# Local attention in a two-layer transformer: where VectorE scales and rotates queries and keys, and when GpSimd may work beside it

## The chip, the cores and the metric

The kernel runs on one core of a Trainium2 chip (trn2). The metric is device time in microseconds of one launch, so lower is better. The core's engines are TensorE (PE in the profile, with PEld for its weight loads), VectorE (DVE), ScalarE (ACT), GpSimd (POOL) and SyncE (SP), each with its own queue of instructions; they are held to each other by semaphores only.

## The reference

The network has four sublayers, each followed by a layer norm: a causal single-head attention, a grouped attention with a mixture of experts, a 16-head attention, and a two-layer local transformer. Only the last one's attention is touched here. The input is 32 sequences of 256 tokens of width 128. In each of its two layers, per sequence (four windows of 64 tokens):

```python
h = shift_token(x)
q, k, v = split(h @ wqkv, 3)            # 8 heads of 64
q = l2norm(q) * qs ; k = l2norm(k) * ksc
q = q*cos*scale + rotate_half(q)*sin*scale
k = k*cos/scale + rotate_half(k)*sin/scale
sim  = (8*q) @ k.T over own and previous window, masked
attn = softmax(sim) ; out = attn @ v
x = x + out @ wo
```

followed by a gated feed-forward.

## The kernel before

`windowed_attention` (from line 1907) is called twice (lines 2484 and 2486), with 32 sequences each. One sequence is 256 tokens, held as 2 tiles of 128 partitions; the queries of one sequence, like its keys, are an array of 128 partitions by 16 (tile, head) pairs by 64, or 128 x 1024 in float32. Each engine runs the same hand-written software pipeline, `run_window_steps` (from line 1877): a step `s` does the front of sequence s+1 (projection, norms, rotation), the scores of s, the softmax and the weighing of s-1, and the end of s-2. The order within a step is written out per engine in a function `step`. Of the 32 steps in which a sequence's scores are made, the first has no softmax beside it and the last no front.

The parts that matter for the change:

- **ScalarE** (`take_raw`, line 2190) copies the projected queries and keys from PSUM to `raw[c]` (c is 0 for queries, 1 for keys), two copies of 128 x 512 each. Before it overwrites `raw[c]` it waits for the last sequence's rotation of that array (`q_rotated`, `k_rotated`). `square` (line 2198) squares them for the norms; `take_m` (line 2223) copies the turned maxima.
- **GpSimd** (`rotate`, line 2278) does the rotation: two products of half an array with the sine table (`times_sin`, line 2271; 128 x 512 each) into `swapped[c]`, for the queries also the product with the cosine table (`times_cos`, line 2265, 128 x 1024) into `turned[0]`, then the sum of the two (line 2287) and the signal `q_rotated` or `k_rotated`. The queries' cosine product waits on GpSimd for `q_ready` (VectorE has scaled the last sequence's queries out of the same `turned[0]`); the keys' sum waits for `k_cos_ready`. The sines wait for `raw[c]` alone.
- **VectorE** (`step`, line 2357) goes, in this order: `maximum(s-1, 1)` (second half of the row maxima, from PSUM), `split_max` (lines 2337 and 2339: the maxima as a high and a low bfloat16 part, which TensorE turns), `scale(s, 0)` and `scale(s, 1)` (line 2320, times the inverse norm), `turn_k(s+1)` (line 2266 on VectorE, the keys' cosine product), `residual(s-2)` (line 2354), two `sums` of squares (line 2302), three `normalise` (lines 2346 and 2348), `maximum(s, 0)` (first half of the maxima), and `norms(s+1)`, which is twelve small instructions of 128 x 32 (lines 2306, 2307 and the helper at 63 to 68) on the sums of squares, with a drain ahead of nearly each.
- **TensorE** (`step`, line 2094): the projections of q and k for s+1, `turn_m` (transposes of the split maxima of s-1), `turn_attn`, the turned scores in two halves with `project_out` beside them, `weigh` head by head, `turn_heads` for q and k of s, `scores(s, 0)`, the transposes of h of s+2 and `scores(s, 1)`. It waits for `m_rows_ready` ahead of `turn_m`, for `mt_copied` ahead of the second half of `turn_attn`, for `q_ready` and `y_taken` (VectorE's residual) ahead of `turn_heads` of q, for `k_ready` ahead of that of k, and for VectorE's `norm_done` ahead of `weigh` of head 6.

GpSimd's queue holds nothing else in this stage, and SyncE's holds loads of x and copies of v. There is no planner: the order of each queue is the text of its `step`.

Of the kernel before, what the change touches and what calls it, by code (L numbers as in the profile page):

```python
# [85 lines left out]
def seq(x_res, n):  # L86

    return x_res[:, bass.ds(n * (TILES * D), TILES * D)].rearrange("p (t d) -> p t d", t=TILES)
# [1807 lines left out]
def wait_count(eng, sem, count):  # L1896

    if not (isinstance(count, int) and count <= 0):
        eng.wait_ge(sem, count)
# [7 lines left out]
def windowed_attention(nc, n_seq, layer, src, dst, consts, w, ahead=()):  # L1907
# [5 lines left out]
    with ExitStack() as stack:  # L1913
# [25 lines left out]
        bank = [room.psum(f"bank{r}", [P, 512]) for r in range(2)]  # L1939
        m_turned = ps_o[1][:, :].bitcast(BF16)  # L1940
        names = ("zeroed ht_done ht_copied q_done k_done v_done q_raw k_raw v_taken q_squared k_squared "
                 "k_cos_ready q_rotated k_rotated q_ready k_ready qt_done qt_copied kt_done kt_copied "
                 "s_done max_done m_rows_ready mt_done mt_copied st_done exp_done o_done norm_done "
                 "at_done at_copied y_done y_taken summed")
        sem = {k: room.sem(k) for k in names.split()}
# [316 lines left out]
        def by_tile(a):  # L2262
            return a[:, :, :].rearrange("p (t h) d -> p t h d", t=TILES)

        def times_cos(eng, c):
            return eng.tensor_tensor(by_tile(turned[c]), by_tile(raw[c]),  # L2266
                                     cos[c][:, :, :].unsqueeze(2).broadcast_to([P, TILES, LH, LD]), ALU.mult)

        @block.gpsimd
        def _(pool):  # L2270
            def times_sin(c):
                half = [P, TILES, LH, LD // 2]
                x, b = by_tile(raw[c]), by_tile(swapped[c])
                for a, other in ((0, LD // 2), (LD // 2, 0)):
                    pool.tensor_tensor(b[:, :, :, a:a + LD // 2], x[:, :, :, other:other + LD // 2],  # L2275
                                       sin[c][:, :, a:a + LD // 2].unsqueeze(2).broadcast_to(half), ALU.mult)

            def rotate(s, c):
                pool.wait_ge(sem["qk"[c] + "_raw"], s.n * 2 + 2)
                times_sin(c)  # L2280
                if c == 0:
                    wait_count(pool, sem["q_ready"], s.n)
                    times_cos(pool, 0)
                pool.drain()
                if c == 1:
                    pool.wait_ge(sem["k_cos_ready"], s.n + 1)
                pool.tensor_tensor(turned[c][:, :, :], turned[c][:, :, :], swapped[c][:, :, :], ALU.add)\  # L2287
                    .then_inc(sem["qk"[c] + "_rotated"], 1)

            def step(s, do_scores, attend, finish, front, front2):  # L2290
                if front:
                    rotate(s + 1, 0)
                    rotate(s + 1, 1)

            pool.wait_ge(sem["zeroed"], 2)
            run_window_steps(pool, n_seq, step)

        @block.vector
        def _(dve):
            def sums(s, c):  # L2300
                dve.wait_ge(sem["qk"[c] + "_squared"], s.n + 1)
                dve.tensor_reduce(sq_sum[:, c, :], squares[c][:, :, :], AX_X, ALU.add).then_inc(sem["summed"], 1)

            def norms(s):
                dve.drain()
                dve.tensor_scalar(minus_half[:, :, :], sq_sum[:, :, :], 1e-24, -0.5, ALU.max, ALU.mult)
                dve.tensor_scalar(sq_sum[:, :, :], sq_sum[:, :, :], 1e-24, None, ALU.max)
                for part in range(4):
                    inverse_root(dve, part, sq_sum[:, :, :], minus_half[:, :, :], guess[:, :, :], inv_norm[:, :, :])

            def turn_k(s):
                dve.drain()
                dve.wait_ge(sem["k_raw"], s.n * 2 + 2)
                times_cos(dve, 1).then_inc(sem["k_cos_ready"], 1)

            def scale(s, c):
                dve.drain()
                dve.wait_ge(sem["qk"[c] + "_rotated"], s.n + 1)
                wait_count(dve, sem["qk"[c] + "t_done"], s.n * 2)
                dve.tensor_tensor(scaled[c][:, :, :], turned[c][:, :, :],  # L2320
                                  inv_norm[:, c, :].unsqueeze(2).broadcast_to([P, TILES * LH, LD]), ALU.mult)\
                   .then_inc(sem["qk"[c] + "_ready"], 1)

            def maximum(s, g):
                top = neg_top[:, :, :].rearrange("p t (g u r) -> p g r u t", u=2, r=2)
                for r in range(2):
                    dve.wait_ge(sem["s_done"], s.n * 4 + g * 2 + r + 1)
                    dve.tensor_reduce(top[:, g, r, :, :], ps_s[r][:, :].rearrange("p (u t c) -> p u t c", u=2, t=TILES),  # L2328
                                      AX_X, ALU.max, negate=True).then_inc(sem["max_done"], 1)

            def split_max(s):

                top = neg_top[:, :, :].rearrange("p t (j c) -> p t c j", c=2)
                m = m_rows[:, :, :].rearrange("p t (c r) -> p t c r", c=2)
                high, low = m[:, :, :, 0:LH // 2], m[:, :, :, HEADS // 2:HEADS // 2 + LH // 2]
                dve.drain()
                dve.tensor_copy(high, top)
                dve.drain()
                dve.tensor_tensor(low, top, high, ALU.subtract).then_inc(sem["m_rows_ready"], 1)

            def normalise(s, group):
                first, many = OUT_GROUPS[group]
                dve.wait_ge(sem["o_done"], s.n * 3 + group + 1)
                o = ps_o[group % 2][:, 0:TILES * many * VW].rearrange("p (t h c) -> p t h c", t=TILES, c=VW)
                i = inv[:, :, first:first + many]
                dve.reciprocal(i, o[:, :, :, LD])
                dve.drain()
                dve.tensor_tensor(attn[:, :, first * LD:(first + many) * LD].rearrange("p t (h d) -> p t h d", d=LD),  # L2348
                                  o[:, :, :, 0:LD], i.unsqueeze(3).broadcast_to([P, TILES, many, LD]), ALU.mult)\
                   .then_inc(sem["norm_done"], 1)  # L2350

            def residual(s):
                dve.wait_ge(sem["y_done"], s.n + 1)
                dve.tensor_tensor(seq(dst, s.n), bank[0][:, 0:S].rearrange("p (t d) -> p t d", t=TILES),  # L2354
                                  seq(src, s.n), ALU.add).then_inc(sem["y_taken"], 1)

            def step(s, do_scores, attend, finish, front, front2):
                if attend:
                    maximum(s - 1, 1)
                    split_max(s - 1)  # L2360
                if do_scores:
                    scale(s, 0)
                    scale(s, 1)
                if front:
                    turn_k(s + 1)
                if finish:
                    residual(s - 2)
                if front:
                    sums(s + 1, 0)
                    sums(s + 1, 1)  # L2370
                if attend:
                    for group in range(len(OUT_GROUPS)):
                        normalise(s - 1, group)
                if do_scores:
                    maximum(s, 0)
                if front:
                    norms(s + 1)

            for r in range(2):
                dve.memset(shifted[r][0:1, :, D // 2:D], 0.0)  # L2380
                dve.memset(v_ext[r][64:P, 0, :, :], 0.0)
                dve.memset(v_ext[r][:, 1:BLOCKS:2, :, LD:VW], 1.0)
            dve.memset(m_rows[:, :, :].bitcast(U32), 0)
            dve.drain().then_inc(sem["zeroed"], 1)
            for c in range(2):

                q = scales[:, c, :].unsqueeze(1)
                dve.tensor_tensor(cos[c][:, :, :], cos[c][:, :, :], q.broadcast_to([P, TILES, LD]), ALU.mult)
                for a, b in ((0, LD // 2), (LD // 2, 0)):
                    dve.tensor_tensor(sin[c][:, :, a:a + LD // 2], sin[c][:, :, a:a + LD // 2],  # L2390
                                      q[:, :, b:b + LD // 2].broadcast_to([P, TILES, LD // 2]), ALU.mult)
            dve.drain().then_inc(sem["zeroed"], 1)
            run_window_steps(dve, n_seq, step)


# [223 lines left out]
```

## Time and profile before

| | us |
|---|---|
| median of 3 runs (lowest, highest) | 4067.61 (4066.99, 4078.36) |
| the profiled execution's own time | 4068.39 |
| its span, first to last instruction | 4066.4 |
| busy: PE / PEld / DVE / ACT / POOL | 3269.7 / 2056.8 / 2891.4 / 1931.8 / 1705.4 |
| first windowed attention, about | 2190 to 2952 |
| second windowed attention, about | 3140 to 3880 |

The span is the profile's own clock and lies 2.0 us below the time of the same execution. A row of a timeline has the start in the span, the duration, engine, line, operation, output<-input by name and shape, how many instructions were merged, and in brackets how long the engine had been idle before and what released it.

### The profile page before, as it was taken

Reading aid. Unit: us, or ns where it says so; the run is one execution under the profiler, and the core shown is the slowest. Engines: PE = TensorE matmul, PEld = TensorE weight load, DVE = VectorE, ACT = ScalarE, POOL = GpSimd, SP = SyncE. Lnnn points to the kernel's source line nnn. Section 1 sums busy time; section 2 is a strip of 40 time slices with the busy share of each in tenths; the row PEclk is TensorE's granted clock in tenths of the full one; section 3 lists DMA queues with packets and bytes.
Section 4 is the critical chain, followed back from the end, with each engine's and each line's share of the span. In section 5 each row is a group of like instructions: output and inputs, shape, how many; then the busy total and the mean of one; then the engine's idle time right before and its main releaser. Section 6 shows DMA issues by size and latency. Waiting matters only on the chain. (4 is left out here: it accounts for less than half of the span.)

```text
span 4066.4 us, 100338 instructions
## 1 busy us (share of the span) xinstructions
PE 3269.7 (80%) x35658; PEld 2056.8 (51%) x35677; DVE 2891.4 (71%) x7309; ACT 1931.8 (48%) x3774; POOL 1705.4 (42%) x1604
## 2 busy tenths in 40 slices
PE   6688888888367578888886888888887888888878
PEld 5445454454245344444443655555544555555644
DVE  6777677675434467777775888888645888888757
ACT  4445555554033246666664555555423455555422
POOL 1233333331435433333233656565423666565534
PEclk9889999999588889999998999999988999999989
DMA  2300000000012200000000010101011100101011
GB/s 80 102 29 6 6 6 6 6 4 1 29 49 69 70 13 7 5 6 5 6 2 21 22 26 21 26 21 25 14 42 28 27 22 21 26 21 26 18 36 48
DMA packets 171519, 101.57 MB, mean 25 GB/s; under 512 B 81306, under 2 KB 154572, under 8 KB 171340
## 3 DMA queue, kind: packets, MB, share of 16 engines
q1 hardware_dynamic: 167244, 91.02, 8.7%
q0 software_dynamic: 4096, 8.40, 0.7%
q8 instruction: 84, 1.38, 0.1%
q14 instruction: 95, 0.78, 0.1%
HBM read 34.23 MB, written 20.45 MB: 13 GB/s over the span
## 5 line engine op out<-in xcount | busy, mean ns | idle before, releaser
L2275 POOL TENSOR_TENSOR win_swapped<-win_raw,win_w_sin 128x512 f32<-128x512 f32 x256 | 380.1, 1506 | 467.5 <-ACT win_raw L2195 467.5
L1996 PE MATMUL win_bank<-win_w_w_qkv,win_h_t 128*128 128x512 f32 x768 | 393.5, 636 | 3.6 <-ACT win_h_t L2188 2.0
L908 DVE TENSOR_REDUCE mha_neg_top<-mha_ps_s 128x2 f32<-128x512 f32 x512 | 341.4, 685 | 62.9 <-PE mha_ps_s L517 59.3
L717 ACT ACTIVATE mha_probs<-mha_ps_st 128x512 f32<-128x512 f32 x512 | 293.3, 600 | 180.9 <-PE mha_ps_st L523 180.9
L717 ACT ACTIVATE gqa_probs<-gqa_ps_st 128x384 f32<-128x384 f32 x512 | 251.5, 491 | 258.6 <-PE gqa_ps_st L532 255.7
L2287 POOL TENSOR_TENSOR win_turned<-win_turned,win_swapped 128x1024 f32<-128x1024 f32 x128 | 352.6, 2755 | 21.4 <-issue 10.6
L2320 DVE TENSOR_TENSOR win_scaled<-win_turned,win_inv_norm 128x1024 f32<-128x1024 f32 x128 | 289.2, 2259 | 23.2 <-issue 22.9
L2195 ACT COPY win_raw<-win_bank 128x512 f32<-128x512 f32 x256 | 149.5, 585 | 189.9 <-PE win_bank L1996 177.7
L2266 DVE TENSOR_TENSOR win_turned<-win_raw,win_w_cos 128x1024 f32<-128x1024 f32 x64 | 200.0, 3126 | 37.0 <-ACT win_raw L2195 27.1
L905 DVE TENSOR_REDUCE gqa_neg_top<-gqa_ps_s 128x1 f32<-128x128 f32 x512 | 146.4, 286 | 103.6 <-PE gqa_ps_s L528 93.5
L906 DVE TENSOR_REDUCE gqa_neg_top<-gqa_ps_s 128x1 f32<-128x256 f32 x512 | 211.6, 413 | 0.1
L513 PE MATMUL mha_ps_s<-mha_k_t,mha_q_t 64*128 64x256 bf16 x512 | 147.8, 290 | 73.2 <-DVE mha_neg_top L908 45.4
L2214 ACT COPY win_qk_t<-win_bank 128x512 f32<-128x512 f32 x256 | 138.0, 589 | 126.0 <-PE win_bank L2002 126.0
L2328 DVE TENSOR_REDUCE win_neg_top<-win_ps_s 128x4 f32<-128x512 f32 x256 | 165.1, 687 | 45.8 <-PE win_ps_s L2019 37.4
L1996 PEld LDWEIGHTS win_bank<-win_w_w_qkv,win_h_t 128*128 128x128 f32 x768 | 123.1, 192 | 144.0 <-ACT win_raw L2195 80.7
L2266 POOL TENSOR_TENSOR win_turned<-win_raw,win_w_cos 128x1024 f32<-128x1024 f32 x64 | 151.8, 2372 | 98.3 <-DVE win_scaled L2320 98.3
L2002 PE MATMUL win_bank<-net_ident,win_scaled 128*128 128x128 f32 x1024 | 142.3, 283 | 60.0 <-DVE net_x_res L2354 42.0
L2056 PEld LDWEIGHTS win_ps_o<-win_v_ext,win_probs 128*64 128x64 f32 x4096 | 141.0, 138 | 96.6 <-issue 69.1
L2230 ACT ACTIVATE win_probs<-win_ps_t 128x512 f32<-128x512 f32 x256 | 138.9, 594 | 101.9 <-PE win_ps_t L2044 101.9
L2056 PE MATMUL win_ps_o<-win_v_ext,win_probs 128*64 128x65 f32 x4096 | 176.2, 229 | 13.1 <-DVE win_attn L2348 12.2
L511 PE MATMUL gqa_ps_s<-gqa_k_t,gqa_q_t 64*128 64x128 bf16 x512 | 117.6, 230 | 84.6 <-DVE gqa_neg_top L906 72.3
L2207 ACT COPY win_v_ext<-win_bank 128x512 f32<-128x512 f32 x128 | 74.7, 586 | 197.5 <-PE win_bank L1996 109.8
(352 smaller groups left out, 9632.7 us busy)
## 6 DMA issues: line engine op xcount, KB each, us to landing
win_v_ext<-win_v_ext SPq DMA_DIRECT2D x64, 260.0 KB, 3.4
win_v_ext<-win_v_ext SPq DMA_DIRECT2D x64, 130.0 KB, 3.3
moe_rows_in<-in_const_zeros SPq DMA_DIRECT2D x20, 256.0 KB
moe_xs<-moe_rows_in SPq DMA_DIRECT2D x20, 256.0 KB, 3.0
moe_rows_out<-moe_y SPq DMA_DIRECT2D x20, 256.0 KB
sha_x_in<-in_x SPq DMA_DIRECT2D x32, 128.0 KB, 2.2
net_x_res<-in_x SPq DMA_DIRECT2D x32, 128.0 KB, 2.2
gqa_x_in<-net_x_res SPq DMA_DIRECT2D x32, 128.0 KB, 2.0
```

What stands on the lines that cost most here:

```text
L513: pe.matmul(out[:, 0:S], q[:, 0:P], k[:, :], start=True, stop=True)
L717: act.activation(probs[:, (u ^ 1) % 8, 0:n_cols], ps_st[u % 2][:, 0:n_cols], ACT.Exp, scale=scale)\
L906: last = dve.tensor_reduce(neg_top[:, 1, h:h + 1], ps_s[h % 2][:, P:3 * P], AX_X, ALU.max, negate=True)
L908: last = dve.tensor_reduce(neg_top[:, :, h:h + 1], ps_s[h % 2][:, :].rearrange("p (t c) -> p t c", t=TILES), AX_X, ALU.max, negate=True)
L1996: pe.matmul(bank[t][:, :], h_t[:, t * P:(t + 1) * P], w_qkv[:, c, :], start=True, stop=True).then_inc(sem[done], 1)
L2056: last = pe.matmul(ps_o[group % 2][rows_of(p), at:at + VW], probs[h // 4][:, h % 4, blocks_of(b, 1)], v_ext[s.slot][:, b, h, :], start=Tru ...
L2195: act.copy(raw[c][:, t * LH:(t + 1) * LH, :], bank[t][:, :].rearrange("p (h d) -> p h d", d=LD)).then_inc(sem[f"{kind}_raw"], 1)
L2266: return eng.tensor_tensor(by_tile(turned[c]), by_tile(raw[c]), cos[c][:, :, :].unsqueeze(2).broadcast_to([P, TILES, LH, LD]), ALU.mult)
L2275: pool.tensor_tensor(b[:, :, :, a:a + LD // 2], x[:, :, :, other:other + LD // 2], sin[c][:, :, a:a + LD // 2].unsqueeze(2).broadcast_to(h ...
L2287: pool.tensor_tensor(turned[c][:, :, :], turned[c][:, :, :], swapped[c][:, :, :], ALU.add)\
L2320: dve.tensor_tensor(scaled[c][:, :, :], turned[c][:, :, :], inv_norm[:, c, :].unsqueeze(2).broadcast_to([P, TILES * LH, LD]), ALU.mult)\
L2328: dve.tensor_reduce(top[:, g, r, :, :], ps_s[r][:, :].rearrange("p (u t c) -> p u t c", u=2, t=TILES), AX_X, ALU.max, negate=True).then_in ...
```

## The change

VectorE gets the queries' cosine product too, `norms` moves from the end of a step to just behind `split_max` of the next one, and GpSimd's rotation of a sequence waits for VectorE's last cosine product before its first sine. A new semaphore `q_cos_ready` is counted up, and nothing waits for it.

```diff
-                 "k_cos_ready q_rotated k_rotated q_ready k_ready qt_done qt_copied kt_done kt_copied "
+                 "q_cos_ready k_cos_ready q_rotated k_rotated q_ready k_ready qt_done qt_copied kt_done kt_copied "
...
             def rotate(s, c):
                 pool.wait_ge(sem["qk"[c] + "_raw"], s.n * 2 + 2)
+                if c == 0:
+                    pool.wait_ge(sem["k_cos_ready"], s.n + 1)
                 times_sin(c)
-                if c == 0:
-                    wait_count(pool, sem["q_ready"], s.n)
-                    times_cos(pool, 0)
                 pool.drain()
-                if c == 1:
-                    pool.wait_ge(sem["k_cos_ready"], s.n + 1)
                 pool.tensor_tensor(turned[c][:, :, :], turned[c][:, :, :], swapped[c][:, :, :], ALU.add)\
                     .then_inc(sem["qk"[c] + "_rotated"], 1)
...
-            def turn_k(s):
-                dve.drain()
-                dve.wait_ge(sem["k_raw"], s.n * 2 + 2)
-                times_cos(dve, 1).then_inc(sem["k_cos_ready"], 1)
+            def turn(s, c):
+                dve.drain()
+                dve.wait_ge(sem["qk"[c] + "_raw"], s.n * 2 + 2)
+                times_cos(dve, c).then_inc(sem["qk"[c] + "_cos_ready"], 1)
...
                 if do_scores:
+                    norms(s)
                     scale(s, 0)
                     scale(s, 1)
                 if front:
-                    turn_k(s + 1)
+                    turn(s + 1, 0)
+                    turn(s + 1, 1)
                 if finish:
                     residual(s - 2)
...
                 if do_scores:
                     maximum(s, 0)
-                if front:
-                    norms(s + 1)
```

## Rows read from the trace of the kernel before

**Rows 1.** The page, its first part: busy time of each engine over the span.
```profile
PE 3269.7 (80%) x35658; PEld 2056.8 (51%) x35677; DVE 2891.4 (71%) x7309; ACT 1931.8 (48%) x3774; POOL 1705.4 (42%) x1604
```

**Rows 2.** Windows: stretch, length, busy PE, PEld, DVE, ACT, POOL, clock, DMA share, GB/s.
```profile
2430.00:2630.00 200.00, 174.20 (x2441) 116.09 (x2441) 168.38 (x263) 104.06 (x176) 120.77 (x62) 0.99 0.11 24
```

**Rows 3.** Waits, 2450 to 2900: total us, times, longest.
```profile
PE win_ps_o L2077 <- DVE win_m_rows L2339: 30.7, 20, 1.6
```

**Rows 4.** Timeline of TensorE over one steady step.
```profile
2705.72 1.04 PE L2019 MATMUL win_ps_s<-win_qk_t 64*64 64x128 f32 x32
2706.69 3.79 PE L1996 MATMUL win_bank<-win_w_w_qkv,win_h_t 128*128 128x512 f32 x8
2712.03 0.28 PE L2077 MATMUL win_ps_o<-net_ident_bf,win_m_rows 128*128 128x128 bf16 x2 [1.54 <-DVE win_m_rows L2339]
...
2720.58 1.06 PE L2002 MATMUL win_bank<-net_ident,win_scaled 128*128 128x128 f32 x8 [0.86 <-DVE net_x_res L2354]
...
2723.48 0.45 PE L2056 MATMUL win_ps_o<-win_v_ext,win_probs 128*64 128x65 f32 x8 [0.20 <-DVE win_attn L2348]
```

**Rows 5.** Timeline of VectorE over the same step.
```profile
2703.88 1.29 DVE L2328 TENSOR_REDUCE win_neg_top<-win_ps_s 128x4 f32<-128x512 f32 x2 [0.54 <-PE win_ps_s L2019]
2705.26 0.18 DVE L2306 TENSOR_SCALAR win_minus_half<-win_sq_sum 128x32 f32<-128x32 f32 x1
...
2708.11 1.29 DVE L2328 TENSOR_REDUCE win_neg_top<-win_ps_s 128x4 f32<-128x512 f32 x2
2709.49 1.18 DVE L2337 CAST win_m_rows<-win_neg_top 128x16 bf16<-128x16 f32 x1
2710.75 1.14 DVE L2339 TENSOR_TENSOR win_m_rows<-win_neg_top,win_m_rows 128x16 bf16<-128x16 f32 x1
2712.05 1.22 DVE L2320 TENSOR_TENSOR win_scaled<-win_turned,win_inv_norm 128x1024 f32<-128x1024 f32 x1 [0.16 <-issue]
2713.43 3.36 DVE L2320 TENSOR_TENSOR win_scaled<-win_turned,win_inv_norm 128x1024 f32<-128x1024 f32 x1 [0.16 <-issue]
2716.96 3.14 DVE L2266 TENSOR_TENSOR win_turned<-win_raw,win_w_cos 128x1024 f32<-128x1024 f32 x1 [0.17 <-issue]
2720.03 0.41 DVE L2354 TENSOR_TENSOR net_x_res<-win_bank,net_x_res 128x256 f32 x1
2720.36 2.33 DVE L2302 TENSOR_REDUCE win_sq_sum<-win_squares 128x16 f32<-128x1024 f32 x2
...
2722.87 0.56 DVE L2348 TENSOR_TENSOR win_attn<-win_ps_o,win_inv 128x384 f32<-128x384 f32 x1
```

**Rows 6.** Timeline of GpSimd over the same step.
```profile
2709.38 2.48 POOL L2275 TENSOR_TENSOR win_swapped<-win_raw,win_w_sin 128x512 f32<-128x512 f32 x2 [7.11 <-ACT win_raw L2195]
2713.35 2.36 POOL L2266 TENSOR_TENSOR win_turned<-win_raw,win_w_cos 128x1024 f32<-128x1024 f32 x1 [1.50 <-DVE win_scaled L2320]
2715.85 3.17 POOL L2287 TENSOR_TENSOR win_turned<-win_turned,win_swapped 128x1024 f32<-128x1024 f32 x1
2718.97 3.50 POOL L2275 TENSOR_TENSOR win_swapped<-win_raw,win_w_sin 128x512 f32<-128x512 f32 x2
2722.67 2.35 POOL L2287 TENSOR_TENSOR win_turned<-win_turned,win_swapped 128x1024 f32<-128x1024 f32 x1 [0.20 <-issue]
```

**Rows 7.** Timeline of ScalarE in the same step: last raw copy, copy of the maxima.
```profile
2710.52 0.58 ACT L2195 COPY win_raw<-win_bank 128x512 f32<-128x512 f32 x1 [0.22 <-PE win_bank L1996]
2712.34 0.37 ACT L2225 COPY win_m_t<-win_ps_o 128x256 bf16<-128x256 bf16 x1 [1.24 <-PE win_ps_o L2077]
```

**Rows 8.** Timeline of VectorE, last sequences of the first layer: GpSimd has ended.
```profile
2910.25 1.29 DVE L2328 TENSOR_REDUCE win_neg_top<-win_ps_s 128x4 f32<-128x512 f32 x2 [0.55 <-PE win_ps_s L2019]
...
2915.86 0.17 DVE L2337 CAST win_m_rows<-win_neg_top 128x16 bf16<-128x16 f32 x1
```

**Rows 9.** Timeline of VectorE, first norms of the first layer, first and last instruction.
```profile
2202.17 0.18 DVE L2306 TENSOR_SCALAR win_minus_half<-win_sq_sum 128x32 f32<-128x32 f32 x1
...
2212.89 0.19 DVE L68 SCALAR_TENSOR_TENSOR win_inv_norm<-win_sq_sum,win_guess 128x32 f32<-128x32 f32 x1
```

## The prediction, on record before the changed kernel was built

> **What bounds the kernel now.** I read the page first: TensorE is busy 80% of the span, VectorE 71%, nothing else over half [rows 1]. That is a mean over stages, so I went to the stage that the diff touches. In 200 us of it TensorE is busy 174 and VectorE 168, at a granted clock of 0.99, the upper of its two levels, 2.4 GHz [rows 2]. Neither is full, so the question is which waits end last. From the first half of the maxima at 2703.88 to the same place nine steps on, at 2910.25 [rows 5, 8], a step takes 22.93 us.
>
> In TensorE's step three waits are for VectorE [rows 4]: 1.54 us ahead of the transposes of the split maxima, 0.86 ahead of the query heads (for the residual, which stands in VectorE's queue behind everything large), 0.20 ahead of the weighing. The first recurs: 30.7 us in 20 steps [rows 3]. Together 2.60 us. The last 0.54 us that VectorE waits for TensorE ahead of a maximum [rows 5] shows that the two hold each other in turn.
>
> Why is VectorE late? Lay its timeline over GpSimd's. The sines are two instructions in 2.48 us from 2709.38 [rows 6], so the first ends at 2710.62 and the second at 2711.86; the cast ends at 2710.67 and the subtraction at 2711.89 [rows 5]. Where GpSimd is silent the same cast takes 0.17 [rows 8]. The second scaling starts at 2713.43, GpSimd's cosine product runs to 2715.71, and the scaling ends at 2716.79: 2.28 us of waiting and 1.08 of work. The keys' cosine product starts at 2716.96, GpSimd's sum runs to 2719.02, and 1.08 us later it is done. So an instruction of one engine waits for the running one of the other and then needs its usual time. The first scaling, with GpSimd waiting, took 1.22 [rows 5]. GpSimd pays too: its sum took 3.17 where 2.35 is possible [rows 6].
>
> **The change part by part**, in offsets from the first maximum (2703.88 = 0), one steady step.
>
> *Removed from beside GpSimd.* The cast and subtraction go from 1.18 and 1.14 to 0.17 each: 1.98 saved. The second scaling goes from 3.36 to 1.22: 2.14 saved. The keys' cosine goes from 3.14 to 1.22: 1.92 saved. Sum 6.04 off VectorE's queue.
>
> *Added to VectorE.* The queries' cosine product is nowhere on VectorE in the trace before. Bounds: 1.08 (what was left of the keys' product after its wait) and 3.14 (the whole of it). I take the 1.22 of a scaling of the same shape alone, plus 0.16 for the drain ahead: 1.38.
>
> *Moved.* Norms run from 2705.26 to 2708.11 [rows 5], 2.9 us. But the second half of the scores ends at 2706.76 [rows 4], so only 1.35 us of it held up the second maximum at 2708.11; the rest lay beside TensorE. Behind the split all 2.9 stand in front of the scalings. The cover that it loses costs 2.9 of VectorE's time, the 1.35 comes back.
>
> *The new VectorE step.* First maximum 0 to 1.29; wait for the scores, second maximum 2.94 to 4.23; cast at 4.32, subtraction done at 4.8; norms 4.85 to 7.75; scalings at 7.95 and 9.33; queries' cosine 10.7, keys' 12.1 to 13.3. Raw queries and keys are there: the last copy ends at 2711.10, offset 7.2 [rows 7]. Then the residual (0.41) to 13.7, the sums (2.33) to 15.9, the first normalising (0.8 with its reciprocal) to 16.7. Before, the keys' cosine ended at 16.2.
>
> *GpSimd.* It loses 2.36 (the queries' cosine) and starts at 13.3: sines 2.48, gap 0.20, sum 2.35, the same again, 10.1 in all, done at 23.4. Queued behind its new wait are both arrays' rotations, and for those wait ScalarE's raw copies and VectorE's scalings of the next step. In a step of 20.6 the raw copy of the keys is due at 5.8 + 20.6 = 26.4 and the cast at 24.9, so 3.0 and 1.5 us are left. Beside GpSimd's new stretch VectorE does the residual, sums, normalisings and maxima; before, the residual (0.41), the sums (2.33) and the normalising (0.56) ran beside GpSimd's sines and sum from 2718.97 to 2725.02 [rows 5, 6] with no wait in them. I cost that at nothing. The queues of SyncE and all transfers keep their order.
>
> *TensorE.* The maxima are ready at 4.8; its projections end at 2710.48, offset 6.6 [rows 4]. The wait of 1.54 goes. What is late next: ScalarE is still in its raw copies until 7.2, so the copy of the turned maxima (0.37) ends at 7.7 and not 0.37 behind the transposes. TensorE needs it for the second tile of the attention transposes, which it would reach at 7.4. I put 0.35 of new waiting there: net 1.19. The query heads then come due at 14.7; the residual is done at 13.7, so the 0.86 goes, with 1.0 us to spare. Head 6 comes due at 17.4, the normalising is done at 16.7: the 0.20 goes, 0.7 to spare. Saved per step: 1.19 + 0.86 + 0.20 = **2.25 us**, a step of 20.6 or 20.7. From then on TensorE's own work sets the step.
>
> *How many.* 30 of the 32 steps of each layer have front, scores and softmax: 60 x 2.25 = 135 us. *The edges.* In the first steps GpSimd works beside the norms, which then take 2202.17 to 2213.08, 10.9 us in place of 2.9 [rows 9]. After the change it starts later, by the keys' cosine, but has 4.8 us less to do there (its 2.36, and the 2.48 of the next queries' sines, which now wait), and scalings and cosines behind it stand alone (4.1 less, 1.4 more). I take 4.5 a layer, between 0 and 7. In the last step without a front the maxima come 1.35 earlier: 1.5, between 0 and 3. Sum 12 for both layers.
>
> Sum against the profiled execution: its span of 4066.4 and 2.0 around it, 4068.4, which is 0.8 above the median of the runs. 4068.4 - 135 - 12 = **3921 us**.
>
> Bounds: the wait for ScalarE is between 0 and 0.7 (the whole of its lateness, as the transposes of one tile may or may not cover it), 21 us either way; the edges between 0 and 20; if both cosines cost 0.6 more than the scaling, 0.2 a step comes through the slack of 1.0, 12 us. The case itself: 3890 to 3955.
>
> **The rivals.**
>
> *Less (about 3985).* GpSimd's stretch ends late and meets the cast and the subtraction again: 2.0 us, of which 1.0 is slack at the residual, so 1.0 a step, 60 us. It decides if GpSimd ends over 1.5 us later than I reckon. For: its durations are the least certain. Against: it loses an instruction, and nothing of VectorE's two-input work stands in its way. Chance 0.14.
>
> *More (about 3880).* The step sheds also the wait for ScalarE and the edges give their most: 21 + 10 and some clock. For: the clock was 0.99 and not 1.00. Chance 0.08.
>
> *Slower (about 4350).* The norms in their new place fall under GpSimd's rotation and cost 10.9 rather than 2.9 [rows 9]. Then the residual is 8.0 late, 7.0 over its slack, each step is 27.6, 60 x 4.7 = 282 more. Point of decision: GpSimd must still be at work at 25.4 for the first of them, and until 33 for all. Against: the loop limits itself; from one start of GpSimd to the next there are 10.1 of its own work, one scaling and two cosines (4.1), which is 14.2, so it catches up unless its work doubles. For: the first steps do show it. I put unknown waits of the new order here too. Chance 0.08.
>
> *No change (4068).* TensorE has more busy time than VectorE [rows 2]; if the 2.60 us of waits stood only where TensorE would idle anyway, as for ScalarE's copies or the exponentials, they would come back under another name, all of them. Against: the copies of the maxima and the exponentials follow TensorE's own transposes, and move with them. The Trainium skill, page Perfetto Trace Analysis, section Identifying the Most-Contended Engine, says to optimise first the engine with the highest occupancy; by that rule this change, which works on the second, would leave the time. By the waits, the idle part of the first is what VectorE can give back. Chance 0.04.
>
> **How the numbers follow.** The main case has 0.66. Main, less and more are all over 0.3% faster (about what a measurement of this kernel can tell from no change, 12 us): 0.88. No change 0.04, slower 0.08. The range 3885 to 3985 holds the main case and half or more of less and more; outside lie about 0.2.
>
> **What would show it right or wrong.** Cast and subtraction at 0.17 and both scalings and cosines near 1.22 in steady steps; norms at 2.9 behind the split; GpSimd's first sine behind the keys' cosine, its rotation in 10.1 without a gap; TensorE's wait for the split maxima gone and a small one for ScalarE's copy in its place; a step of 20.6. Wrong: cosines near 3, norms over 3 in steady steps, the residual still named before the query heads, or a lower granted clock.

## The result and the profile after

The changed kernel takes 3907.05 us (median of 4 runs, 3904.83 to 3910.21) against 4067.3 for the kernel before on the same chip: a ratio of 0.9601, 95% interval 0.9583 to 0.9619, or 160 us less. The forecast was 3921 with a range of 3885 to 3985. The profiled execution spans 3908.4 us, 158.0 less than before.

| busy us | before | after |
|---|---|---|
| PE | 3269.7 | 3243.0 |
| DVE | 2891.4 | 2616.4 |
| POOL | 1705.4 | 1443.3 |

VectorE does one large product more in each of 64 sequences, and its busy time falls by 275 us. That is how waiting for another engine's running instruction looks in a profile: it is counted as busy. The windows view after, with the columns of [rows 2]:

```profile
2430.00:2630.00 200.00, 192.06 (x2756) 130.60 (x2752) 143.41 (x306) 115.15 (x197) 93.61 (x59) 1.00 0.12 27
```

TensorE now works 192 of 200 us (174 before), VectorE 143 (168 before), and the granted clock is 1.00, the level of 2.4 GHz, throughout.

The timeline of VectorE after, one steady step from the first maximum, as in [rows 5]:

```profile
2611.00 1.29 DVE L2325 TENSOR_REDUCE win_neg_top<-win_ps_s 128x4 f32<-128x512 f32 x2 [0.54 <-PE win_ps_s L2019]
2613.95 1.29 DVE L2325 TENSOR_REDUCE win_neg_top<-win_ps_s 128x4 f32<-128x512 f32 x2 [1.66 <-PE win_ps_s L2019]
2615.33 0.17 DVE L2334 CAST win_m_rows<-win_neg_top 128x16 bf16<-128x16 f32 x1
2615.70 0.17 DVE L2336 TENSOR_TENSOR win_m_rows<-win_neg_top,win_m_rows 128x16 bf16<-128x16 f32 x1 [0.19 <-issue]
2615.96 0.18 DVE L2303 TENSOR_SCALAR win_minus_half<-win_sq_sum 128x32 f32<-128x32 f32 x1
...
2619.03 1.22 DVE L2317 TENSOR_TENSOR win_scaled<-win_turned,win_inv_norm 128x1024 f32<-128x1024 f32 x1
2620.42 1.23 DVE L2317 TENSOR_TENSOR win_scaled<-win_turned,win_inv_norm 128x1024 f32<-128x1024 f32 x1 [0.16 <-issue]
2621.82 2.54 DVE L2266 TENSOR_TENSOR win_turned<-win_raw,win_w_cos 128x1024 f32<-128x1024 f32 x2 [0.17 <-issue]
2624.28 0.42 DVE L2351 TENSOR_TENSOR net_x_res<-win_bank,net_x_res 128x256 f32 x1
2624.61 2.33 DVE L2299 TENSOR_REDUCE win_sq_sum<-win_squares 128x16 f32<-128x1024 f32 x2
...
2631.26 1.29 DVE L2325 TENSOR_REDUCE win_neg_top<-win_ps_s 128x4 f32<-128x512 f32 x2 [0.55 <-PE win_ps_s L2019]
```

Cast and subtraction cost 0.17 (1.18 and 1.14 before), each scaling 1.22 (the second was 3.36), the two cosine products 2.54 together (one was 3.14). The step is 2631.26 - 2611.00 = 20.26 us; the next one is 20.43, and the two alternate. Before, mostly 22.46 and 23.19 alternated from cast to cast. In the mean 22.83 became 20.35.

GpSimd and TensorE in the same step:

```profile
2604.00 2.52 POOL L2275 TENSOR_TENSOR win_swapped<-win_raw,win_w_sin 128x512 f32<-128x512 f32 x2 [10.27 <-DVE win_turned L2266]
...
2611.61 2.35 POOL L2284 TENSOR_TENSOR win_turned<-win_turned,win_swapped 128x1024 f32<-128x1024 f32 x1
2624.44 2.52 POOL L2275 TENSOR_TENSOR win_swapped<-win_raw,win_w_sin 128x512 f32<-128x512 f32 x2 [10.47 <-DVE win_turned L2266]
```

```profile
2613.82 3.78 PE L1996 MATMUL win_bank<-win_w_w_qkv,win_h_t 128*128 128x512 f32 x8
2617.44 0.28 PE L2077 MATMUL win_ps_o<-net_ident_bf,win_m_rows 128*128 128x128 bf16 x2
2617.56 0.63 PE L2063 MATMUL win_bank<-net_ident,win_attn 128*128 128x128 f32 x4
2618.60 0.63 PE L2063 MATMUL win_bank<-net_ident,win_attn 128*128 128x128 f32 x4 [0.41 <-ACT win_raw L2195]
...
2625.43 1.09 PE L2002 MATMUL win_bank<-net_ident,win_scaled 128*128 128x128 f32 x8
```

GpSimd waits over 10 us for VectorE's cosine and costs nothing by it: its stretch of 9.96 us (2604.00 to 2613.96) ends 1.4 us ahead of the next cast. The three waits of [rows 4] are gone. In their place stands the small one for ScalarE, 0.41 in this step.

### The profile page after: what moved, and what is told of

It is laid out like the page before. It is cut to its first block and busy times, and to the rows that moved or that the text cites. A ratio compares the mean times of both kernels' runs of the same rounds, so it can differ in the third digit from the quotient of the medians.

```text
span 3908.4 us, 100430 instructions
## 1 busy us (share of the span) xinstructions
PE 3243.0 (83%) x35677; PEld 2048.4 (52%) x35677; DVE 2616.4 (67%) x7373; ACT 1920.5 (49%) x3774; POOL 1443.3 (37%) x1540
## 5 line engine op out<-in xcount | busy, mean ns | idle before, releaser
L2275 POOL TENSOR_TENSOR win_swapped<-win_raw,win_w_sin 128x512 f32<-128x512 f32 x256 | 321.1, 1277 | 682.5 <-DVE win_turned L2266 682.5
L2284 POOL TENSOR_TENSOR win_turned<-win_turned,win_swapped 128x1024 f32<-128x1024 f32 x128 | 301.7, 2357 | 18.2
L2266 DVE TENSOR_TENSOR win_turned<-win_raw,win_w_cos 128x1024 f32<-128x1024 f32 x128 | 156.8, 1225 | 40.2 <-ACT win_raw L2195 24.6
L2317 DVE TENSOR_TENSOR win_scaled<-win_turned,win_inv_norm 128x1024 f32<-128x1024 f32 x128 | 156.9, 1225 | 21.9 <-issue 16.4
L2068 PE MATMUL win_bank<-win_w_w_out,win_attn_t 128*128 128x128 f32 x1024 | 149.6, 291 | 7.4 <-ACT win_attn_t L2220 1.5
L548 PE MATMUL mha_ps_pv<-mha_probs,mha_v_ext 128*32 128x256 f32 x2048 | 152.8, 421 | 1.2 <-ACT mha_probs L717 1.2
```

Of the source, the lines that this page charges most:

```text
L548: last = pe.matmul(out, v_ext[s.slot][:, t, vhead(h), :], p, start=t == 0, stop=t == 1)
L2068: last = pe.matmul(bank[0][:, t * D:(t + 1) * D], attn_t[:, c, t * P:(t + 1) * P], w_out[:, c, :], start=c == 0, stop=c == INNER // P - 1)
L2317: dve.tensor_tensor(scaled[c][:, :, :], turned[c][:, :, :], inv_norm[:, c, :].unsqueeze(2).broadcast_to([P, TILES * LH, LD]), ALU.mult)\
```

## The experiments

Two theories were set against each other. **A:** an instruction of VectorE and one of GpSimd wait for each other, which made VectorE late; kept apart, TensorE's own work sets the step. **B:** the gain is of GpSimd's shorter work and VectorE's order, not of the wait.

The change has three parts: the wait ahead of the sines (W), the queries' cosine on VectorE (Q), the norms behind the split (N). All eight combinations were run. In each, the mean step is taken from the starts of the casts. The runs were made on several chips, on which the kernel before took 4066.6 to 4071.8 us; each ratio below is to the kernel before on the same chip.

| parts | run | median us | step us |
|---|---|---|---|
| none | before | 4067 | 22.83 |
| W | e1_wait_only | 3983 | 21.30 |
| Q | e3_queries_only | 4039 | 22.30 |
| N | e2_norms_only | 4237 | 25.60 |
| W, N | e5_no_queries_move | 3912 | 20.35 |
| W, Q | e6_no_norms_move | 3918 | 20.35 |
| Q, N | e7_no_wait | 4214 | 25.4 (23.95 to 26.5) |
| W, Q, N | after | 3907 | 20.35 |

The wait is in every combination that is over 1% faster. Alone it leaves 0.95 us a step to be had, and either of the other two parts beside it brings the step to 20.35.

**The wait alone** (from before):

```diff
                 pool.wait_ge(sem["qk"[c] + "_raw"], s.n * 2 + 2)
+                if c == 0:
+                    pool.wait_ge(sem["k_cos_ready"], s.n + 1)
                 times_sin(c)
...
-                if c == 1:
-                    pool.wait_ge(sem["k_cos_ready"], s.n + 1)
```

> From the kernel before, one edit: GpSimd's sines of the queries wait for VectorE's cosine product of the keys; the queries' cosine stays on GpSimd and the norms stay at the end of the step. Theory A (the two engines wait for each other's running instruction, and without that TensorE's own work sets the step at 20.3 us): cast, subtraction and second scaling fall to 0.17 and 1.22, but GpSimd's stretch is 12.5 us and runs into the norms, so the loop between the two is about 21.3; step 20.9 to 21.4, time 3935 to 3970. Theory B (the gain comes from the shorter GpSimd work and the order of VectorE's queue, not from the wait): little changes, 4040 to 4075.

3982.65 us, ratio 0.9788 (0.9771 to 0.9806). The step came as expected, the time 13 us over the range. The edges are longer: from ScalarE's first raw copy of the first layer to the first cast it takes 38.5 us (29.3 in the changed kernel), and from the last cast of the first layer to the first of the second 229.6 (220.6). VectorE at the end of GpSimd's stretch, then GpSimd:

```profile
2612.09 1.59 DVE L2306 TENSOR_SCALAR win_minus_half<-win_sq_sum 128x32 f32<-128x32 f32 x1
...
2618.14 0.17 DVE L2337 CAST win_m_rows<-win_neg_top 128x16 bf16<-128x16 f32 x1
```

```profile
2611.28 2.36 POOL L2287 TENSOR_TENSOR win_turned<-win_turned,win_swapped 128x1024 f32<-128x1024 f32 x1
```

The first norm, 0.18 us of work, waits until GpSimd's last sum is over at 2613.64. Of the gain of 160 us 84 are there. Of the rest the longer step is 57 (0.95 x 60) and the edges 18. e5 and e6 each take the overlap away or shrink it to 0.15 us, in different ways, and step at 20.35, so it is what costs the 0.95.

**The norms alone** (from before):

```diff
                 if do_scores:
+                    norms(s)
                     scale(s, 0)
...
-                if front:
-                    norms(s + 1)
```

> From the kernel before, one edit: norms move behind the split of the maxima; GpSimd as before. Theory A: cast and subtraction come ahead of GpSimd's sines and cost 0.17 each, but the norms now run beside the sines and stretch from 2.9 to about 4.7 us, and second scaling and keys' cosine still cost 3.3 and 3.1, so the residual is about 3.5 us late for the query heads; step 23.5 to 24, time 4090 to 4140, slower than before. Theory B (the place of the norms brings the gain, since the maxima are ready sooner): 3980 to 4030.

4236.82 us, ratio 1.0408 (1.0391 to 1.0426): slower, as A said and B did not, but 97 us above A's range. The norms stretched as worked out, 2620.90 to 2625.84, 4.9 us, and only two of the twelve did so:

```profile
2621.76 1.10 DVE L66 TENSOR_TENSOR win_sq_sum<-win_sq_sum,win_minus_half 128x32 f32<-128x32 f32 x1
2622.94 1.15 DVE L68 SCALAR_TENSOR_TENSOR win_guess<-win_sq_sum,win_guess 128x32 f32<-128x32 f32 x1
```

What was left out is TensorE's clock. TensorE of this run, two successive steps (the view ends within the last row, whose eight take 1.97):

```profile
2583.16 1.94 PE L2002 MATMUL win_bank<-net_ident,win_scaled 128*128 128x128 f32 x8 [3.80 <-DVE net_x_res L2354]
2585.03 1.14 PE L2056 MATMUL win_ps_o<-win_v_ext,win_probs 128*64 128x65 f32 x16
...
2608.74 1.06 PE L2002 MATMUL win_bank<-net_ident,win_scaled 128*128 128x128 f32 x8 [3.73 <-DVE net_x_res L2354]
2609.74 0.81 PE L2056 MATMUL win_ps_o<-win_v_ext,win_probs 128*64 128x65 f32 x16
2610.48 1.75 PE L2002 MATMUL win_bank<-net_ident,win_scaled 128*128 128x128 f32 x7
```

After a wait of 3.8 us for the residual eight transposes take 1.94 us where they take 1.09 in the changed kernel; in the next step the first eight take 1.06 and the second eight are the slow ones. The windows view gives a granted clock of 0.92 and 0.93 for 2300 to 2500 and 2500 to 2700, where the changed kernel has 1.00. So some of the work behind that wait goes at the lower level of 1.2 GHz. Row against row with the changed kernel, the transposes and what stands between and behind them, this is 1.4 us in the one step and 1.5 in the other; without it the step of 25.6 would be about 24.2, an estimate, where A had 23.5 to 24.

**The queries' cosine alone** (from before): `times_cos(pool, 0)` and its wait leave GpSimd, VectorE's `turn_k` becomes `turn(s, c)` and is called for both, and each sum of GpSimd waits for its own cosine.

```diff
                 times_sin(c)
-                if c == 0:
-                    wait_count(pool, sem["q_ready"], s.n)
-                    times_cos(pool, 0)
                 pool.drain()
-                if c == 1:
-                    pool.wait_ge(sem["k_cos_ready"], s.n + 1)
+                pool.wait_ge(sem["qk"[c] + "_cos_ready"], s.n + 1)
```

> From the kernel before, one edit: the queries' cosine product goes to VectorE; GpSimd's sines start as soon as the raw queries are there and only its sums wait for the cosines; norms at the end of the step. Theory A: cast and subtraction stay at 1.2 and 1.1, both scalings and the queries' cosine cost 1.2, the keys' cosine waits behind GpSimd's sum (3.4); step 21.7 to 22.1, time 3985 to 4020. Theory B (VectorE's queue gets longer by an instruction of 3 us if nothing keeps GpSimd off): 4150 or more.

4038.97 us, ratio 0.9925 (0.9906 to 0.9944). Cast 1.19 and subtraction 1.14, scalings 1.22, both cosines 4.75, close to what A had. The time is 19 us above A's range, of which the step of 22.30, 0.2 over its range, is 12: TensorE's waits of 1.55 for the maxima, 0.19 for the weighing and 0.34 for the residual are all still there. B's 4150 is far off.

**GpSimd's work taken away** (from before; order and waits untouched):

```diff
+                pool.tensor_tensor(swapped[c][:, :, 0:1], raw[c][:, :, 0:1], raw[c][:, :, 0:1], ALU.mult)
-                for a, other in ((0, LD // 2), (LD // 2, 0)):
+                for a, other in ():
...
-                    times_cos(pool, 0)
+                    pool.tensor_tensor(turned[0][:, :, 0:1], raw[0][:, :, 0:1], raw[0][:, :, 0:1], ALU.mult)
...
-                pool.tensor_tensor(turned[c][:, :, :], turned[c][:, :, :], swapped[c][:, :, :], ALU.add)\
+                pool.tensor_tensor(turned[c][:, :, 0:1], turned[c][:, :, 0:1], raw[c][:, :, 0:1], ALU.add)\
```

> From the kernel before, GpSimd's sines, queries' cosine and sums shrink to one column of each head (so the rotation is left out of the result), VectorE's queue unchanged, norms at the end of the step. Theory A: VectorE's cast, subtraction, second scaling and keys' cosine fall to 0.2, 0.2, 1.2 and 1.2 with no order changed, and TensorE's 20.3 us set the step: time 3895 to 3915, the same as the changed kernel. Theory B: VectorE's rows keep their durations and the time stays above 4000.

3902.14 us (3895.35 to 3902.47), ratio 0.9587 (0.9571 to 0.9603); step 20.35. No instruction of VectorE was touched in the steps, and:

```profile
2605.71 0.17 DVE L2338 CAST win_m_rows<-win_neg_top 128x16 bf16<-128x16 f32 x1
...
2607.68 1.23 DVE L2321 TENSOR_TENSOR win_scaled<-win_turned,win_inv_norm 128x1024 f32<-128x1024 f32 x1 [0.16 <-issue]
2609.07 1.23 DVE L2266 TENSOR_TENSOR win_turned<-win_raw,win_w_cos 128x1024 f32<-128x1024 f32 x1 [0.17 <-issue]
```

The whole gain is had by making GpSimd nearly silent, and no more than that: theory A, in one run. It does not by itself tell the wait from the shorter work of GpSimd; e1 (all of the work, with the wait) and e5 below do. The other direction shows too. One of GpSimd's small sums, 0.25 us elsewhere, falls on VectorE's second scaling, which ends at 2608.91, and ends 0.1 us behind it:

```profile
2607.96 1.05 POOL L2288 TENSOR_TENSOR win_turned<-win_turned,win_raw 128x16 f32<-128x16 f32 x1
```

**The queries' cosine back on GpSimd** (from the changed kernel):

```diff
                 times_sin(c)
+                if c == 0:
+                    wait_count(pool, sem["q_ready"], s.n)
+                    times_cos(pool, 0)
...
-                    turn(s + 1, 0)
-                    turn(s + 1, 1)
+                    turn_k(s + 1)
```

> The changed kernel with the queries' cosine product back on GpSimd (between its sines and its sum), the wait and the place of the norms kept. Theory A: VectorE has 1.4 us less, GpSimd's stretch is 12.5 us and ends about when the next cast is due; TensorE still sets the step at 20.3 to 20.5: time 3900 to 3925. Theory B (the load moved off GpSimd is the gain): GpSimd's longer stretch holds up the next step, 3960 or more.

3911.71 us, ratio 0.9607 (0.9591 to 0.9623): with the wait and the norms in place this part is worth nothing that can be measured. GpSimd's last sum ends at 2617.31 and VectorE's cast starts at 2617.69, so it clears by 0.4 us:

```profile
2614.96 2.35 POOL L2287 TENSOR_TENSOR win_turned<-win_turned,win_swapped 128x1024 f32<-128x1024 f32 x1
```

```profile
2617.69 0.18 DVE L2337 CAST win_m_rows<-win_neg_top 128x16 bf16<-128x16 f32 x1
```

**The norms back at the end** (from the changed kernel; the diff of the second experiment in reverse):

> The changed kernel with the norms back at the end of the step. Theory A: GpSimd's stretch ends just as the norms begin, they end before the second maximum delays anything for long, and TensorE sets the step at 20.3 to 20.6: time 3895 to 3925. Theory B (their place is worth the 1.35 us by which they held up the second maximum): 3975 to 3995.

3918.24 us, ratio 0.9632 (0.9616 to 0.9648). The mean steady step is that of the changed kernel; 11 us lie between the medians and the two intervals just touch. The first norm waits a little for GpSimd's last sum, without a loss in the step:

```profile
2610.10 0.33 DVE L2303 TENSOR_SCALAR win_minus_half<-win_sq_sum 128x32 f32<-128x32 f32 x1
```

What is left between them lies at the edges: from the first raw copy to the first cast it takes 35.6 us (29.3 in the changed kernel), between the layers 227.5 (220.6). B's 1.35 us a step is excluded.

**Without the wait** (from the changed kernel):

```diff
-                if c == 0:
-                    pool.wait_ge(sem["k_cos_ready"], s.n + 1)
                 times_sin(c)
                 pool.drain()
+                pool.wait_ge(sem["qk"[c] + "_cos_ready"], s.n + 1)
```

> The changed kernel without the wait ahead of the sines: they start with the raw queries, only the sums wait for the cosines. Theory A: the norms run beside the sines and stretch to about 4.7 us, the keys' cosine waits for GpSimd's sum, the residual is about 3.3 us late for the query heads; step 23.3 to 23.8, time 4080 to 4130, slower than the kernel before. Theory B: 3905 to 3930, as the wait only delays GpSimd.

4214.4 us, ratio 1.0349 (1.0331 to 1.0367). The two other parts together, without the wait, are slower than nothing at all. TensorE waits 3.2 and 3.5 us for the residual in turn, close to the 3.3 expected, and again the clock (0.93 and 0.94 in the windows) makes the step longer than the sum. Here one run has both levels behind the same waits:

```profile
2574.58 1.06 PE L2002 MATMUL win_bank<-net_ident,win_scaled 128*128 128x128 f32 x8 [3.53 <-DVE net_x_res L2350]
2576.19 1.09 PE L2002 MATMUL win_bank<-net_ident,win_scaled 128*128 128x128 f32 x8
...
2673.22 1.94 PE L2002 MATMUL win_bank<-net_ident,win_scaled 128*128 128x128 f32 x8 [3.54 <-DVE net_x_res L2350]
2676.16 1.97 PE L2002 MATMUL win_bank<-net_ident,win_scaled 128*128 128x128 f32 x8
```

Six steps of the first layer keep the upper level throughout and last 23.95 to 24.12 us, near A's 23.3 to 23.8; the other steady ones last 25.0 to 26.5. So the lower clock goes with 1 to 2.5 us more in a step.

**Slack of VectorE, from above.** The queries' cosine twice (from the changed kernel):

```diff
+                if c == 0:
+                    times_cos(dve, c)
+                    dve.drain()
                 times_cos(dve, c).then_inc(sem["qk"[c] + "_cos_ready"], 1)
```

> The changed kernel with the queries' cosine product done twice on VectorE (1.38 us more in a step, same result). Theory A: of these about 0.7 us are slack ahead of the residual, the rest delays the query heads; 0.5 to 0.8 us a step, time 3935 to 3960. If VectorE set the step: 1.38 x 60 = 83 us more, 3990. If VectorE had more slack than worked out: 3905 to 3910.

3960.53 us, ratio 0.9737 (0.9721 to 0.9754); step 21.14. The three products take 3.84 us (two took 2.54), so 1.3 more gave 0.8 a step: 0.5 us was slack. That is A's answer; the time is 0.5 us over its range. The wait is where it was expected:

```profile
2617.07 1.06 PE L2002 MATMUL win_bank<-net_ident,win_scaled 128*128 128x128 f32 x8 [0.46 <-DVE net_x_res L2354]
```

**Slack of VectorE, from below.** Norms only for the first sequence (from the changed kernel):

```diff
-                    norms(s)
+                    if isinstance(s.n, int) and s.n == 0:
+                        norms(s)
```

> The changed kernel with the norms left out for all sequences but the first (the others are scaled by the first one's). VectorE has 2.9 us less in 62 of 64 steps, right ahead of its scalings. Theory A (TensorE sets the step): the steady step stays at 20.3 and only the edges gain; time 3885 to 3907. If VectorE set the step: 2.9 x 62 = 180 less, 3727.

3909.45 us, ratio 0.9602 (0.9587 to 0.9617), and the steps 20.26 and 20.43 as in the changed kernel. With 2.9 us less in nearly every step VectorE waits longer and nothing else happens. The edges gained 3 us at most: from the first cast of the first layer to the last of the second it takes 1477.8 us (1481.2 in the changed kernel). The first cast comes 6.4 us later than in the changed kernel, at 2233.56, but so does all of the stage: its first raw copy starts at 2204.33 (2197.83). That place lies ahead of every edit here and differs between the runs, from 2192.3 to 2204.3.

**The maxima earlier** (from the changed kernel):

```diff
                         pe.wait_ge(sem["q_raw"], s.n * 2 + 2 + t + 1)
+                        if t == 1 and attend:
+                            turn_m(s - 1)
                         project(s + 1, 1, t, "k_done")
...
                 for t in range(TILES):
+                    if m and t == 1:
+                        take_m(s - 2)
                     act.wait_ge(sem[f"{kind}_done"], s.n * 2 + t + 1)
```

> The changed kernel with TensorE's transposes of the split maxima ahead of its last key projection, and ScalarE's copy of them ahead of its last raw copy; same result. What it tests is the one new wait that the prediction named: TensorE waits 0.41 to 0.55 us for ScalarE ahead of the second tile's attention transposes. If the copy of the maxima is what is late, the wait falls to about 0.1 to 0.2 us (the last raw copy, which ends 0.1 after that), 0.3 a step: time 3885 to 3895. If the wait is the raw copy's own place, no gain: 3900 to 3912.

3903.2 us (3900.01 to 3909.49, 5 runs), ratio 0.9588 (0.9574 to 0.9601). Its interval overlaps that of the change, so it is not shown to be faster. Its trace is clearer than its time: the steps are 20.14 and 20.22, 0.17 less in the mean, which over 60 steps is 10 us. TensorE's waits for ScalarE from 2450 to 2850 (total us, times, longest), first in this run, then in the changed kernel:

```profile
PE win_bank L2063 <- ACT win_raw L2199: 5.2, 19, 0.3
```

```profile
PE win_bank L2063 <- ACT win_raw L2195: 4.5, 11, 0.4
PE win_bank L2063 <- ACT win_m_t L2225: 4.4, 8, 0.5
```

8.9 us in 19 waits became 5.2. The copy of the maxima was the late one in the alternate steps, the raw copy's own place in the others; both halves of the expectation hold in part.

## Why the prediction was right

*The cause.* "An instruction of one engine waits for the running one of the other and then needs its usual time" is confirmed by e4: no row of VectorE was edited, and cast, second scaling and keys' cosine fell to 0.17, 1.23 and 1.23. No semaphore stands in the program for this wait, so semaphores are not all that holds these two engines to each other, as the section on the chip has it. The rows also show who takes part. Beside GpSimd's work wait the instructions of VectorE with two inputs in SBUF and the small casts and scalar ones; the sums (2.33 for two), the normalising (0.56, one input from PSUM) and the residual (0.42) do not, before or after. The Trainium skill, page SBUF — State Buffer, section Who interferes with whom, says this of the two engines: they share one pair of ports, the pair is held for a whole instruction, and the other engine's instruction is blocked until then. By that page a VectorE instruction with two SBUF inputs contends with a GpSimd instruction that reads SBUF, a reduction does not, and one with at most one SBUF input stays out only outside the modes that use both ports, which a cast or a `tensor_scalar` can enter. The traces agree, with the numbers above: the cast, with one input in SBUF, did wait (1.18 for 0.17), and so did the `tensor_scalar` of e1 (1.59 for 0.18). Which mode they ran in no run here shows.

*The sum.* In offsets from the first maximum, forecast and measured:

| | forecast | measured |
|---|---|---|
| cast | 4.3 | 4.33 |
| keys' cosine ends | 13.3 | 13.4 |
| GpSimd's stretch | 10.1 | 10.0 |
| maxima turned | 6.6 | 6.44 |
| query heads | 14.7 | 14.43 |
| step | 20.6 | 20.35 |
| saved per step | 2.25 | 2.48 |

*What was mis-sized.* The term 1.19 + 0.86 + 0.20, by 0.23 us a step, which is the 14 us between forecast and measurement. The idle time that a row gives starts where the modelled end of the last matmul lies, but a matmul that is not held up starts before that end: in the changed kernel the projections start at 2613.82 and take 3.78, to 2617.60, and the turning of the maxima starts at 2617.44. Taken from start to start, the first wait was worth 8.15 - 6.44 = 1.71 and not 1.54, the one for the residual 0.93 and not 0.86, and head 6 moved by 0.27 and not 0.20. Against these stands the new wait for ScalarE, 0.37 (forecast 0.35). Together that is 2.54, where the two steps shown differ by 2.50. From cast to cast the 60 steps shed 148 us (forecast 135). The rest of the span's 158 is 10 (forecast 12), but that nearness is in part luck: the edges gave 14 (7.0 ahead of the first cast, 6.2 between the layers, the rest in the last steps), and 4 were lost because the whole stage began later, its first raw copy at 2197.83 where it was 2193.81, in code that the change does not touch.

*The slack.* 1.0 us at the residual was forecast; e8 finds 0.5. The query heads came due 0.3 earlier than I had them, by the same overlap; TensorE starts them 0.14 behind the residual's end (2720.44 and 2720.58 before), which the forecast left out.

*The rivals.* "Slower" named the right mechanism and the right place: e2 and e7 are it, when the wait ahead of the sines is missing. Its price did not come: the norms took 4.9 us and not 10.9, the times were 4237 and 4214 where it had 4350, and about half of e2's loss (1.4 us in each of 60 steps, of 170) is a lower clock that it did not name. With the wait it does not happen, since GpSimd ends in time. "Less" needed GpSimd to end 1.5 us later; it ends where it was forecast. "No change", by the rule that the engine with most busy time bounds, fell: TensorE's idle time was VectorE's to give back, and e9 shows that from there on the rule does hold. VectorE's own busy time misleads here, since about 6 us of it in each step were waits for GpSimd. And the section of the Trainium skill that the prediction cites for this rival, page Perfetto Trace Analysis, section Identifying the Most-Contended Engine, judges TensorE's headroom not by its matmul time but by its weight loads among others; those are 116 of 200 us in [rows 2], less than VectorE's 168, so its rule does not speak as plainly for this rival as the prediction had it.

## What to carry to other kernels

If VectorE and GpSimd both work on SBUF, look for instructions of one whose duration is twice or more its best, and lay the other's timeline over them; such waits count as busy time and stand in no table of waits. Then group each engine's two-input work into a stretch of its own, put reductions and PSUM reads beside the other's stretch, and see that the stretch ends before the next one starts: a margin of 0.4 us was enough (e5), and an overlap of one small instruction cost 1 us a step (e1). When summing what a wait is worth on TensorE, take start to start.

## What was not expected of the hardware

Moving one group of small instructions under GpSimd's work made the kernel 4.1% slower (e2), as much as the whole change gains. Two of twelve instructions took 1.1 us each in place of 0.19, so the group took 4.9 us in place of 2.9; TensorE then waited 3.7 to 3.8 us once per step, and the granted clock in the windows was 0.92 and 0.93 (0.99 in the kernel before), with transposes at 1.94 us for eight instead of 1.09. In e7 waits of 3.2 and 3.5 us are followed by the lower level in most steps and by the upper one in six, so a wait of that length does not fix the level by itself. The kernel before had waits of 0.9 and 1.5 us in its steps and kept 0.99. How long a wait has to be for the clock to fall, and what else decides it, was not tried.
